# Scan slots on one core: who gates and sums the experts' outputs, and where the lanes' denominators are applied

**Trace summary.** How to read it: one execution, slowest core, us unless ns; L and a number is a source line. 1 busy time by engine, 2 the same in 40 slices (tenths; PEclk the granted TensorE clock), 3 DMA queues, 4 the chain that set the end, 5 groups by cost and what they waited for, 6 DMA issues and landing times.

```text
span 687.8 us, 8686 instructions
## 1 busy us (share of the span) xinstructions
PE 561.7 (82%) x2918; PEld 444.9 (65%) x2918; DVE 477.1 (69%) x857; ACT 287.0 (42%) x683; POOL 387.3 (56%) x366
## 2 busy tenths in 40 slices
PE   4979999999999968698686868788687786878665
PEld 4756566566666557587575757677576676757544
DVE  7567868768757558985767676765856756676795
ACT  3422422423422531564545454444534454454324
POOL 6910100310325633698677777677775776767784
PEclk9999999999999968899999999879979997897876
DMA  8320000000000010001101010111010010000102
GB/s 268 94 101 2 0 1 0 1 16 1 0 17 1 0 36 10 16 32 33 29 17 46 16 47 16 31 31 31 17 43 20 16 47 15 17 31 16 31 1 61
DMA packets 16600, 20.80 MB, mean 30 GB/s; under 512 B 2344, under 2 KB 10160, under 8 KB 16428
## 3 DMA queue, kind: packets, MB, share of 16 engines
q1 hardware_dynamic: 16556, 20.26, 9.9%
HBM read 9.76 MB, written 1.05 MB: 16 GB/s over the span
## 4 chain that ended last, share of the span: by engine, by line
PE 57%; DVE 22%; issue 10%; ACT 9%; POOL 1%; DMA 0%; ACTq 0%; DVEq 0%; POOLq 0%
PE bank L568 56%; DVE shared L1464 7%; ACT bank L1110 4%; DVE z_ms L1453 3%; ACT shared L1074 3%; PE bank L571 2%; DVE bank L1439 1%; ACT z_ln L1094 1%; DVE ssum L1457 1%; DVE shared L1298 1%; DVE shared L1433 1%; DVE shared L1303 1%; DVE shared L1221 1%; DVE shared L1409 0%; DMA x<-in_x 0%
## 5 line engine op out<-in xcount | busy, mean ns | idle before, releaser
L568 PE MATMUL bank<-w,shared 128*128 128x128 f32 x1024 | 150.3, 316 | 0.2
L568 PEld LDWEIGHTS bank<-w,shared 128*128 128x128 f32 x1024 | 145.8, 231 | 4.7 <-ACT shared L1101 4.6
L506 POOL TENSOR_TENSOR shared<-shared 128x1024 f32<-128x1024 f32 x36 | 85.0, 2361 | 110.2 <-DVE shared L1464 110.2
L568 PE MATMUL bank<-xnT_lo,wgu_hi 128*128 128x512 f32 x264 | 121.2, 459 | 9.6 <-ACT shared L1101 7.8
L568 PE MATMUL bank<-polar_x,shared 128*128 128x128 f32 x288 | 52.9, 340 | 79.1 <-ACT shared L1074 78.7
L568 PE MATMUL bank<-xnT_hi,wgu_lo 128*128 128x512 f32 x264 | 105.7, 400 | 0.0
L568 PEld LDWEIGHTS bank<-polar_x,shared 128*128 128x128 f32 x288 | 44.7, 237 | 94.1 <-ACT shared L1074 94.1
L568 PE MATMUL bank<-xnT_hi,wgu_hi 128*128 128x512 f32 x264 | 105.0, 398 | 0.0
L1473 DVE TENSOR_TENSOR shared<-shared,bank 128x512 f32<-128x512 f32 x28 | 19.3, 688 | 110.7 <-ACT bank L1110 110.7
L568 PE MATMUL bank<-shared 128*128 128x512 f32 (+3 forms) x280 | 89.6, 440 | 2.0 <-ACT shared L952 1.2
L1464 DVE TENSOR_TENSOR shared<-shared,bank 128x2048 f32<-128x2048 f32 x36 | 82.0, 2278 | 4.7 <-PE bank L568 4.7
(11 more groups left out here) (177 smaller groups left out, 826.0 us busy)
## 6 DMA issues: line engine op xcount, KB each, us to landing
w<-in_w SPq DMA_DIRECT2D x8, 256.0 KB, 3.1
shared<-in_w SPq DMA_DIRECT2D x1, 2048.0 KB, 8.8
left_tok<-state_ext SPq DMA_DIRECT2D x16, 128.0 KB
left_tok<-state_ext SPq DMA_DIRECT2D x8, 192.0 KB
shared<-in_wd SPq DMA_DIRECT2D x1, 1088.0 KB, 12.6
x<-in_x SPq DMA_DIRECT2D x4, 256.0 KB, 3.7
out<-x SPq DMA_DIRECT2D x4, 256.0 KB, 2.3
left_tok<-state_ext SPq DMA_DIRECT2D x4, 254.0 KB
```

Source lines behind the costliest of these rows:

```text
L506: g.tensor_tensor(mix2[:, b % 2].rearrange("p j l m d -> p (j l) (m d)"), mix[:, b % 2, :, :, 0:2].rearrange("p j l m d -> p (j l) (m d)") ...
L568: return nc.tensor.matmul(out, lhsT, rhs, start=start, stop=stop)
```

**Old kernel.**

| what | value |
|---|---|
| time, median of 3 runs | 697.52 us (691.24 to 699.67) |
| profiled execution | 689.52 us |
| its span | 687.8 us |
| mean granted TensorE clock | 0.909 |
| busy: TensorE / VectorE / ScalarE / GpSimd | 82% / 69% / 42% / 56% of the span |

**Reference program.**

```python
# one level of the scan: left is x shifted by d tokens, d = 1, 2, 4, ...
q = left.reshape(B, T, 4, 32); k = right.reshape(B, T, 4, 32)
v = ((left + right) @ W).reshape(B, T, 4, 32)
att = softmax(einsum('btld,btmd->btlm', q, k) * 32 ** -0.5)
z = einsum('btlm,btmd->btld', att, v)
z = z * rsqrt(mean(z * z, -1) + 1e-8) / [1, 2, 3, 4]      # one denominator per lane l
new = left + z.reshape(B, T, C)

# the experts: 8, two of them with a gate other than zero per token
h = relu(einsum('nd,edh->neh', x_flat, w1) + b1)
y = einsum('neh,eho->neo', h, w2) + b2
out_flat = einsum('ne,neo->no', dense_gate, y)
```

**Change tried.**

- VectorE multiplies each tile of the down product by its tokens' gates and adds it to `acc`, straight from PSUM, in four operations; ScalarE's gating goes. For the first expert the four operations only multiply.
- These sums stand one slot later: VectorE's slot n handles block n-2, right after its first operation (`products`), where before it handled block n-1 after the softmax's shift.
- The down product of block n waits for the sums of all blocks before it.
- The lanes' denominators become factors of the logarithm, (1 + lane)^2 / 32: one logarithm of 16 elements per partition (4 tiles x 4 lanes) becomes four, of one lane each, and the exponential writes `z_r`. GpSimd's product with the inverse denominators goes; `scale_z` gets a wait for its engine's own earlier state.

```diff
--- before.py
+++ after.py
@@ -120,7 +120,6 @@
         ident = sb("ident", [P, P])
         ident_bf = sb("ident_bf", [P, P], BF16)
         ones = sb("ones", [P, P])
-        inv_lane = sb("inv_lane", [P, TB, LANES])
 
         x = sb("x", [P, NT, P])
         xnT = sb("xnT", [P, B * N])
@@ -244,7 +243,6 @@
         z_sq = carve(1, [P, 2, TB, LANES, LD + 1])
         z_ms = sb("z_ms", [P, 2, TB, LANES])
         z_ln = sb("z_ln", [P, 2, TB, LANES])
-        z_rs = sb("z_rs", [P, 2, TB, LANES])
         z_r = sb("z_r", [P, 2, TB, LANES])
         zn = carve(1, [P, TB, P])
         mark = used[1]
@@ -286,7 +284,7 @@
         block = ctx.enter_context(nc.Block())
 
         LD_ATTN, LD_L1 = 16 * 3, 16 * 5
-        IDENT_READY, CONSTS = 3, 10
+        IDENT_READY, CONSTS = 3, 6
 
 
         @block.sync
@@ -358,8 +356,6 @@
             g.memset(gcmp[:], 0.0).then_inc(cdone, 1)
             pool.wait_ge(cdone, IDENT_READY)
             g.tensor_copy(ident_bf[:], ident[:]).then_inc(cdone, 1)
-            for lane in range(LANES):
-                g.memset(inv_lane[:, :, lane:lane + 1], 1.0 / (1 + lane)).then_inc(cdone, 1)
 
             sel = s("sel_done")
             g.memset(pair_sel[:], 0.0).then_inc(sel, 1)
@@ -514,13 +510,10 @@
                 g.tensor_tensor(z[:, b % 2].rearrange("p j (l d) -> p (j l) d", l=LANES), m[:, :, 0], m[:, :, 1],
                                 ALU.add).then_inc(s("z_done"), 1)
 
-            def rms_factor(k, b):
-
-                pool.wait_ge(s("zrs_done"), k + 1)
-                g.tensor_tensor(z_r[:, b % 2], z_rs[:, b % 2], inv_lane[:], ALU.mult).then_inc(s("zr_done"), 1)
-
             def scale_z(k, b):
                 pool.wait_ge(s("zr_done"), k + 1)
+
+                pool.wait_ge(s("xtok_done"), B + k)
                 g.tensor_tensor(zn[:].rearrange("p j (l d) -> p j l d", l=LANES),
                                 z[:, b % 2].rearrange("p j (l d) -> p j l d", l=LANES),
                                 z_r[:, b % 2].unsqueeze(3).broadcast_to([P, TB, LANES, LD]), ALU.mult).then_inc(s("zn_done"), 1)
@@ -535,7 +528,6 @@
                     halve_mix(k - 1, (b - 1) % B)
                     add_lanes(k - 1, (b - 1) % B)
                 if before2:
-                    rms_factor(k - 2, (b - 2) % B)
                     scale_z(k - 2, (b - 2) % B)
                     new_state(k - 2, (b - 2) % B)
                 if ahead:
@@ -801,7 +793,7 @@
 
             def gated_biases():
 
-                pe.wait_ge(s("ffn_acc"), (E1 - 1) * B)
+                pe.wait_ge(s("ffn_acc"), E1 * B * TB)
                 for b in range(B):
                     for j in range(TB):
                         last = tr(bank[FREE[b]][0:E1, j * P:(j + 1) * P], gate1[:, b * TB + j])
@@ -852,9 +844,7 @@
                     pe.wait_ge(s("ffn_relu"), (n + 1) * HC)
                     if blk == 0:
                         pe.wait_ge(s(f"ld_w2_{e % 2}"), e // 2 * 16 + 16)
-
-                    after(pe, s("ffn_gated"), n * TB)
-                    after(pe, s("ffn_acc"), n - B)
+                    after(pe, s("ffn_acc"), n * TB)
                 for j in tiles:
                     for c in range(HC):
                         last = mm(bank[7][:, j * P:(j + 1) * P], hT[:, c, j * P:(j + 1) * P],
@@ -1091,25 +1081,19 @@
 
             def rsqrt(k, b):
                 act.wait_ge(s("zms_done"), k + 1)
-                a.activation(z_ln[:, b % 2], z_ms[:, b % 2], ACT.Ln, scale=1.0 / LD).then_inc(s("zln_done"), 1)
-                act.wait_ge(s("zln_done"), k + 1)
-                a.activation(z_rs[:, b % 2], z_ln[:, b % 2], ACT.Exp, scale=-0.5).then_inc(s("zrs_done"), 1)
+
+                for lane in range(LANES):
+                    a.activation(z_ln[:, b % 2, :, lane], z_ms[:, b % 2, :, lane], ACT.Ln,
+                                 scale=float((1 + lane) ** 2) / LD).then_inc(s("zln_done"), 1)
+                act.wait_ge(s("zln_done"), LANES * (k + 1))
+                a.activation(z_r[:, b % 2], z_ln[:, b % 2], ACT.Exp, scale=-0.5).then_inc(s("zr_done"), 1)
 
             def relu(e, blk, c):
                 act.wait_ge(s("ffn_up"), (e * B + blk) * HC + c + 1)
                 after(act, s("ffn_down"), e * B + blk)
                 a.activation(hT[:, c], bank[UP[c]][:], ACT.Relu, bias=b1[:, e, c:c + 1]).then_inc(s("ffn_relu"), 1)
 
-            def gated(e, blk):
-
-                n = e * B + blk
-                act.wait_ge(s("gate1_done"), 1)
-                act.wait_ge(s("ffn_down"), n + 1)
-                for j in range(TB):
-                    t, y = blk * TB + j, bank[7][:, j * P:(j + 1) * P]
-                    a.activation(acc[:, t] if e == 0 else y, y, ACT.Copy, scale=gate1[:, t, e:e + 1]).then_inc(s("ffn_gated"), 1)
-
-            def slot(k, b, this=True, before=True, ahead=True, up=None, down=None, then=None):
+            def slot(k, b, this=True, before=True, ahead=True, up=None, then=None):
                 if ahead:
                     left_out(k + 1, (b + 1) % B)
                 if this:
@@ -1118,8 +1102,6 @@
                     square(k - 1, (b - 1) % B)
                 if then:
                     then()
-                if down:
-                    gated(*down)
                 if up:
                     relu(*up, 0)
                     relu(*up, 1)
@@ -1135,7 +1117,7 @@
                 for j in range(B):
                     up = (lev, j + 1) if j < B - 1 else None if last else (lev + 1, 0)
 
-                    slot(lev * B + (j + 1), (j + 1) % B, up=up, down=(lev, j))
+                    slot(lev * B + (j + 1), (j + 1) % B, up=up)
 
 
             act.wait_ge(s("x1_done"), B)
@@ -1465,22 +1447,25 @@
                    values.broadcast_to([P, TB, LANES, LANES, LD]), ALU.mult).then_inc(s("mix_done"), 1)
 
             def expert_sum(e, blk):
-
-                n = e * B + blk
-                if e > 0:
-                    dve.wait_ge(s("ffn_gated"), TB * (n + 1))
-                    part = acc[:, blk * TB:(blk + 1) * TB].rearrange("p j c -> p (j c)")
-                    tt(part, part, bank[7][:], ALU.add).then_inc(s("ffn_acc"), 1)
+                dve.wait_ge(s("ffn_down"), e * B + blk + 1)
+                for j in range(TB):
+                    t, y = blk * TB + j, bank[7][:, j * P:(j + 1) * P]
+                    if e == 0:
+                        ts(acc[:, t], y, gate1[:, t, e:e + 1], None, ALU.mult).then_inc(s("ffn_acc"), 1)
+                    else:
+                        stt(acc[:, t], y, gate1[:, t, e:e + 1], acc[:, t], ALU.mult, ALU.add).then_inc(s("ffn_acc"), 1)
 
             def slot(k, b, this=True, before=True, summed=None):
                 prev = (k - 1, (b - 1) % B)
                 if this:
                     products(k, b)
+
+                if summed:
+                    expert_sum(*summed)
+                if this:
                     scores(k, b)
                     score_max(k, b)
                     softmax_shift(k, b)
-                if summed:
-                    expert_sum(*summed)
                 if this:
                     exp_sum(k, b)
                     mix_values(k, b)
@@ -1492,14 +1477,13 @@
             slot(0, 0, before=False)
             routing1()
             dve.wait_ge(s("gate1_done"), 1)
-            for lev in range(LEVELS - 1):
-                for j in range(B):
-                    slot(lev * B + (j + 1), (j + 1) % B, summed=(lev, j))
+            for n in range(1, E1 * B + 1):
+                slot(n, n % B, summed=divmod(n - 2, B) if n >= 2 else None)
             for k in range(1, B):
-                slot((LEVELS - 1) * B + k, k)
+                slot((LEVELS - 1) * B + k, k, summed=(E1 - 1, B - 1) if k == 1 else None)
                 if k == 2:
 
-                    dve.wait_ge(s("ffn_acc"), (E1 - 1) * B)
+                    dve.wait_ge(s("ffn_acc"), E1 * B * TB)
                     for b in range(B):
                         dve.wait_ge(s("acc_mm"), b + 1)
                         ab = acc[:, b * TB:(b + 1) * TB].rearrange("p j c -> p (j c)")
```

More of the change, by code:

```diff
@@ L279, in build @@
             "left_tok_cp sum_done prod_done last_prod score_done smax_done ssub_done sexp_done ssum_done v_mm "
-            "mix_done mix2_done z_done zsq_done zms_done zln_done zrs_done "
-            "zr_done zn_done xtok_done ffn_up ffn_relu ffn_down ffn_gated ffn_acc qT_mm v1_mm "
+            "mix_done mix2_done z_done zsq_done zms_done zln_done "
+            "zr_done zn_done xtok_done ffn_up ffn_relu ffn_down ffn_acc qT_mm v1_mm "
             "v1_cp qv_done yp_mm gl1_done o_mul o_done route1_step acc_done  ecmp_zero "
```

**Predicted.** VectorE's floor was 9.25 us a slot, TensorE the next limit; 10.1 us a slot instead of about 12.0 gave 28 x 1.9 = 53 us, with some 4 from first level and end 57, so 640 us, between 620 and 666.

**Outcome.** Faster: a run takes 13.5% less time than it did.

| | before | after |
|---|---|---|
| time, median | 696.17 us | 602.2 us (599.98 to 603.94) |
| ratio after / before | | 0.8653, 95% interval 0.8589 to 0.8717 |
| span of the profiled execution | 687.8 us | 598.3 us |
| mean granted TensorE clock | 0.909 | 0.959 |
| busy: TensorE / VectorE / ScalarE / GpSimd | 82 / 69 / 42 / 56% | 89 / 82 / 45 / 64% |

The profiled execution of the kernel before took 689.52 us, less than any of its timed runs (691.24 to 699.67), so the spans and slots of before are on the short side.

A forecast was written before the change was run, and what follows sets the result against it.

The forecast's parts named there:

- the ring: Scan slot: down products, gatings, sum, mix, square sum, root, copy and values wait in a closed circle; the change cuts it.
- VectorE's idle time of 110.7 us: VectorE before the experts' sum: 28 waits of 3.95 us each, ended by ScalarE's gating; the wait should go.
- TensorE as the limit once the ring is cut: Scan slot: TensorE's estimated 9.3 us of work plus waits sets the pace, 10.1 us a slot instead of about 12.0.
- The waits on TensorE: TensorE in a scan slot: up to 1 us of waits remains, for ReLUs and for VectorE's sums.
- a second ring: Down products wait for VectorE's sum in the same slot; clock falls, 12.5 us slots, about 712 us; chance of slower 0.03.
- VectorE's floor of 9.25 us: VectorE's own work in a scan slot, with ScalarE's exponential in it, allows no slot shorter than 9.25 us.
- Its four terms: VectorE's slot: products to shift 4.60 us, exponential and handover 0.35, exponentials' sum to next products 2.94, four gated operations 1.38.
- The wait for the exponential: VectorE's slot, after the softmax's shift: ScalarE's exponential and its handover take about 0.35 us.
- The first level and the end: Outside the 28 slots with a sum: some 4 us gained.

**Why the prediction was right about the ring and wrong about the limit behind it.**

**The main cause.** The kernel went from 696.17 to 602.2 us (ratio 0.8653), and the gain comes from the lag: VectorE sums the block of experts that TensorE finished a slot earlier, instead of the one that TensorE is just making. With that alone, ScalarE still gating and the old sum of 512 elements kept, the kernel took 602.04 us, as with the whole change (602.2 us); with the lag taken back and the rest of the change kept, 682.11 us, against 697 before. The slot was a ring of down product, gating, sum, mix, square sum, root, copy, values and down product, and the lag cuts it. In both runs the sum's place moved with the lag, between the softmax's shift and the first operation of the slot; what the place alone does was not measured.

**How the gain splits.** In the profiled executions the 28 slots with a sum on VectorE took 339.0 us before, 309.9 when only TensorE's idle stretch was filled with products that nobody reads, and 245.5 after. The first of the 28 stands apart: TensorE was busy at full clock all through it (13.3 us before), the fill only lengthened it (15.5), and it takes 8.8 us after. In the other 27, the fill gave back 31.2 us, which is TensorE's clock that the ring's idle stretches had let fall; from there to the kernel after it is 57.8 us, the ring itself at full clock, 10.9 us against 8.77 in a slot. With the 4.6 us of the first slot that makes the 93.5. The timed runs of before had a mean clock of 0.890 to 0.908 where the profiled one had 0.909, and spans 2 to 10 us longer, so in them the clock's share is probably larger; by how much was not measured. The slots ahead of and behind these 28 lost 2.2 and 2.0 us, which leaves 89.3 of the 89.5 by which the span shrank.

**The forecast that the change would cut the ring was right**, and so was the mark of it, VectorE's idle time of 110.7 us before the 28 old sums: the new sums wait for nothing.

**The step that failed is TensorE as the limit once the ring is cut, "10.1 us a slot".** The forecast took TensorE's busy time in a stretch of before, 36.24 of 47 us at a clock of 0.87, as 9.3 us of work in a slot, and let it set the pace with 0.8 us of waits. Measured, a slot is 8.77 us, and VectorE's own list sets it. That term is 28 x 1.33 = 37 us, where the kernel came out 38 us below the forecast; the smaller errors about cancel. The 9.3 us was no fixed amount of work: it was inflated by the low clock that the old ring had caused. One slot at a clock of 1.00 of the kernel before, and one of the kernel after (us, then busy times with counts of TensorE, its weight loads, VectorE, ScalarE and GpSimd, then the granted clock, DMA share and GB/s):

```profile
396.80:407.70 10.90, 8.23 (x58) 7.08 (x57) 8.04 (x10) 5.74 (x16) 8.63 (x8) 1.00 0.10 25
```
```profile
401.40:410.17 8.77, 8.19 (x58) 7.11 (x58) 8.38 (x13) 5.12 (x15) 8.44 (x7) 1.00 0.11 32
```

TensorE's work in a slot is 8.2 us in both, and the kernel before already showed it in its undisturbed slots. At full clock the down product of a block takes 3.8 us, and 5.4 to 5.5 where the clock fell. Two stretches of the kernel before show both, in the same columns; each holds one down product:

```profile
412.70:418.30 5.60, 5.59 (x35) 5.49 (x35) 2.33 (x3) 1.39 (x5) 5.44 (x6) 0.70 0.12 33
425.20:429.10 3.90, 3.89 (x34) 3.84 (x34) 2.32 (x3) 1.38 (x5) 3.74 (x5) 1.00 0.02 4
```

The kernel before and the kernel after, over the same 250 us of the scan:

```profile
310.00:560.00 250.00, 193.94 (x1183) 171.07 (x1183) 167.75 (x168) 121.07 (x316) 182.31 (x149) 0.90 0.11 29
```
```profile
310.00:560.00 250.00, 230.47 (x1577) 199.03 (x1575) 238.61 (x316) 143.40 (x394) 240.53 (x172) 0.99 0.13 37
```

TensorE did a third more products (1577 against 1183) in 19% more busy time. The full clock is 2.4 GHz, and where the drops lie the chip gave 1.2 GHz for part of the stretch. The Trainium skill (TensorE: Matmul & The Clock Gate, Part 1) says that the default state is throttled and that activity releases it; by that rule a change that takes TensorE's waits away also quickens its work, and the trace agrees: 0.90 became 0.99.

**The waits on TensorE were over-sized too.** The forecast allowed up to 1 us and used 0.8. Measured, TensorE idles 0.21 us for the copy and 0.37 us for VectorE's sums in a slot, as this piece of the timeline of the kernel after has it in brackets:

```profile
405.61 1.16 PE L560 MATMUL bank<-polar_x,shared 128*128 128x128 f32 x8 [0.21 <-ACT shared L1064]
...
407.14 3.81 PE L560 MATMUL bank<-w,shared 128*128 128x128 f32 x32 [0.37 <-DVE shared L1456]
```

The forecast named a second ring as the way to a slower kernel: down products that wait for VectorE's sum in the same slot. The wait exists, as those 0.37 us, but the chain of a slot runs through VectorE and ScalarE's exponential and not through TensorE.

**VectorE's floor of 9.25 us, the forecast's sum of VectorE's own list for one slot, was too high.** Its four terms add up to 9.27, and 8.77 was measured, by the same list. Each gated sum takes 342 ns, and the similar operation of the first layer that the forecast went by took 344. But four in a row cost 1.04 us and not 1.38, since one starts 0.26 us after the other. From the timeline of the kernel after:

```profile
404.21 1.75 DVE L1415 TENSOR_TENSOR shared<-bank,state_ext 128x1536 f32<-128x1536 f32 x1
405.87 1.12 DVE L1456 SCALAR_TENSOR_TENSOR shared<-bank,gate,shared 128x128 f32<-128x128 f32 x4
406.91 2.28 DVE L1421 TENSOR_REDUCE bank<-shared 128x64 f32<-128x2048 f32 x1
```

Another 0.14 us lies between `products` and the shift, 4.46 us beside the sums where it was 4.60: the first gated sum, which does not need the products, starts 0.09 us before `products` has ended, while the reduction behind it before, which does, started 0.03 us after. The wait for the exponential was 0.32 us instead of 0.35. The Trainium skill (VectorE: DVE Perf Modes, the section on the TRN2 errata) has 120 cycles and one per element at 0.96 GHz for an operation from PSUM; an estimate from that page is 258 ns for 128 elements. The trace agrees, with 0.26 us, if that figure is read as the step from start to start.

**The first level and the end were forecast to gain 4 us and lost 4.** The slots of the first expert had no sum on VectorE before and took 7.9 to 8.3 us; with four multiplications they take 8.8. At the end, the slot that now holds the last block's sum went from 7.9 to 8.8 us, and the next from 8.2 to 9.2, with 1.24 us of VectorE's wait for TensorE in it.

**What the rest of the change does.** The denominators as factors of the logarithm, alone on the kernel before, gave 689.85 us (ratio 0.9905): 0.29 us was added to the ring in each slot and more than given back by smaller drops of the clock (0.92 against 0.90 over 250 us of the scan). With the lag in place the parts beside it are worth 0.08 us a slot (8.77 against 8.85), as GpSimd and VectorE are about equally full: over 250 us GpSimd was busy 240.5 us and VectorE 238.6. The medians show nothing of it: what the 28 slots gain by these parts (2.4 us), the three slots of the first expert lose (24.0 to 26.3).

**What to carry to other kernels.**

When one engine waits in the middle of its slot for something that another engine makes in the same slot, follow the waits round. If they close a ring, try a lag of one slot for the consumer first: here it took 95 us off, where the rest of the change, which takes ScalarE's gating out of the ring, took 15 off the closed ring. Price TensorE at the clock it will have once the ring is gone, from a stretch in which it already has it: busy time taken at 0.87 is not work, and a third of this gain came from the clock. For several small operations in a row, take the step from start to start from a trace, not their duration.

**What was unexpected of the hardware.**

- TensorE's clock fell although each idle stretch of the undisturbed slot was 2.7 us long in 10.9 us. With ten more products of 128x512 in that stretch the scan's sum slots ran at full clock, and the kernel was 28 us faster with more work. That the idle stretch, and not a fixed rhythm, is the cause is shown by this run; which stretches set off a drop is not. The length of the stretch alone does not order it: it was 2.2 us with the lag taken back, 2.7 before and 3.0 with the logarithm's factors alone, and the mean clock over the 28 slots was 0.90, 0.89 and 0.93.
- With the clock's drops, equal slots take unequal times in a pattern: 10.4, 11.7 and 12.0 us in turn in one kernel, 11.2 and 12.7 in another. The factors of the logarithm, which put 0.3 us more on the ring, moved the pattern, and the time came out 7 us shorter and not longer.
- Four operations of 342 ns on VectorE without waits between them took 1.04 us from the first start to the next operation's start.
